# Building the edge-count table of a relational graph network in layer 1 instead of layer 0

### Which function is being tuned?

```python
# x: 3125 x 256, 50000 edges (src, dst, etype), sorted by dst; dst ~ 3125 * u**2, so low nodes have many edges
cnt = zeros(N, 4).at[dst, etype].add(1.0)
inv_deg = 1.0 / maximum(cnt[dst, etype], 1.0)
X = _layernorm(x + x @ W(edge_weight, src, dst))
X0 = X
for l in range(4):                                  # the four layers, 0 to 3
    h = einsum('ni,rio->rno', X, weights[l])        # 4 products of each node
    agg = segment_sum(h[etype, src] * inv_deg[:, None], dst)
    out = agg + X @ roots[l] + biases[l]
    X = elu(layernorm(out) * gamma[l] + beta[l]) + X
return _layernorm(X0 + X)
```

### What was edited?

The windows of the table are taken out of layer 0 and put in front of the first 16 tiles of layer 1. Layer 1 then has no table yet, so it gathers all 25 tiles in the order 0 to 24, with as many blocks and visits as layer 0; layers 2 and 3 use the table as before. The counters that depend on the number of gathered blocks and visits per layer get an offset for the tile 0 of layer 1.

```diff
+HOT = 2
+FIRST_ORDER = tuple(range(NT))
...
-            gathers(0, entry(pool, T_P, 1, NT), 0, 0, 0, T_REL)
+            passes = entry(pool, T_P, 1, NT)
+            gathers(0, passes, 0, 0, 0, T_REL)
+            gathers(1, passes, 0, entry(pool, T_LL + 1, 0, L * NT * CYC), entry(pool, T_LM + 1, 0, MAXV), T_REL)
             passes, begin = entry(pool, T_P1, 1, NT), entry(pool, T_START, 0, CYC - 1)
-            for l in range(1, L):
+            for l in range(HOT, L):
...
                     four(t, last_t, t % 2, w_t + last_t, gb_t + last_t)
                     if t > 1:
                         messages(t - 2, True)
-                    for w in windows_after(t):
-                        edge_pairs(w)
...
-            with pe.Fori(1, L - 1) as l:
+            lm, lg = entry(pe, T_LM + 1, 0, MAXV), entry(pe, T_LG + 1, 0, MAXV)
+            pe.wait_ge(s["tiles_landed"], lg + SLOTS)
+            pe.sem_inc(s["passed"], 1)
+            for t in range(NT):
+                for w in windows_before(t):
+                    edge_pairs(w)
+                aggregate(1, t, lm, lg, True, 0, FIRST_ORDER)
+                if t > 0:
+                    node_products(NT + (t - 1 + NT), t - 1, 2)
+            turn(NT + (2 * NT - 1), NT - 1)
+            node_products(NT + (2 * NT - 1), NT - 1, 2)
+            with pe.Fori(HOT, L - 1) as l:
...
+            windows_out(0)
+            windows_out(1)
+            for t in range(NT):
+                elu_exp(NT + t)
+                transposed(NT + (t + NT), t)
+                rows_out(1, t, t)
+                windows_out(t + 2)
             act.wait_ge(s["adj_saved"], 16 * (NW // WQ))
...
                     layer_norm_elu(0, t - 1, t - 1, end_before, features(t - 1))
-                else:
-                    edge_columns()
-                for w in windows_after(t):
-                    edge_pairs(w)
...
+            edge_columns()
+            lm = entry(dve, T_LM + 1, 0, MAXV)
+            for t in range(NT):
+                for w in windows_before(t):
+                    edge_pairs(w)
+                visits = tile_visits(dve, t)
+                weigh_first(t, visits, lm)
+                if t > 0:
+                    layer_norm_elu(1, t - 1, t - 1, lm + tile_end(t - 1), features(t - 1))
+                weigh_rest(t, visits, lm)
+            layer_norm_elu(1, NT - 1, NT - 1, lm + tile_end(NT - 1), features(NT - 1))
             dve.wait_ge(s["inv_all"], 16)
-            with dve.Fori(1, L - 1) as l:
+            with dve.Fori(HOT, L - 1) as l:
```

More of the change, by code:

```diff
@@ L279, in window_visits, with windows_before @@
             return entry(eng, T_BL + w, 0, NC - 1), entry(eng, T_BH + w, 1, NC), entry(eng, T_BO + w, 0, NW * NC)
-        def windows_after(t):
+        def windows_before(t):
             return range(WINDOWS[t], WINDOWS[t + 1]) if t + 1 < len(WINDOWS) else range(0)
         def loads_of(l, t):
-            return (l - 1) * ((NT + 1) // 2 - t % 2) + (t // 2 + 1)
+            return (l - HOT) * ((NT + 1) // 2 - t % 2) + (t // 2 + 1)
         def tile_visits(eng, t):
@@ L349, in _ @@
                     sp.dma_start(wts[:, l, k, R * D:NB], roots[l, k * P:(k + 1) * P, :]).then_inc(s["ld_w2"], 16)
+            convert(entry(sp, T_LL + 1, 0, L * NT * CYC), entry(sp, T_P, 1, NT), 0)
             passes, begin = entry(sp, T_P1, 1, NT), entry(sp, T_START, 0, CYC - 1)
-            with sp.Fori(1, L) as l:
+            with sp.Fori(HOT, L) as l:
                 convert(entry(sp, l + T_LC, 0, L * NT * CYC), passes, begin)
@@ L691, in dense_product @@
                 pe.wait_ge(s[f"ld_h{t % 2}"], loads_of(l, t) * 16)
-                pe.wait_ge(s["adj_ready"], l * NT + (t + 1 - NT))
+                pe.wait_ge(s["adj_ready"], (l - HOT) * NT + (t + 1))
                 pe.sem_inc(s["passed"], 1)
@@ L732, in first_layer, with aggregate @@
                         messages(t - 2, True)
-                    for w in windows_after(t):
-                        edge_pairs(w)
                 messages(NT - 2, False)
                 messages(NT - 1, False)
-            def aggregate(l, t, lm, lg, behind):
+            def aggregate(l, t, lm, lg, behind, first, place):
                 lo_t, last_t, w_t = tile_visits(pe, t)
                 gb_t = entry(pe, T_GB + t, 0, MAXV)
-                pe.wait_ge(s["y_ready"], l * NT + (NT if t < DT + 2 else PLACE[t - 2] + 1 + NT))
+                pe.wait_ge(s["y_ready"], l * NT + (NT if t < first + 2 else place[t - 2] + 1 + NT))
                 root_product(l, t)
@@ L746, in aggregate @@
                     four(t, c, i, lm + w_t + c, lg + gb_t + c)
-                if t <= PAIRS:
+                if first == DT and t <= PAIRS:
                     for u in range(2 * t - 2, min(2 * t, NT)):
                         dense_product(l, u)
-                if behind and t > DT:
-                    turn(l * NT + (PLACE[t - 1] + NT), t - 1)
+                if behind and t > first:
+                    turn(l * NT + (place[t - 1] + NT), t - 1)
                 with pe.Fori(lo_t + 2 * J, last_t + J, J) as c:
@@ L765, in _ @@
                 for t in range(DT, NT):
-                    aggregate(l, t, lm, lg, True)
+                    aggregate(l, t, lm, lg, True, DT, PLACE)
                     if t > DT:
@@ L777, in _ @@
             for t in range(DT, NT):
-                aggregate(L - 1, t, lm, lg, False)
+                aggregate(L - 1, t, lm, lg, False, DT, PLACE)
         @block.scalar
@@ L893, in blocks_in @@
                 for t in range(2 * k, min(2 * k + 2, NT)):
-                    if l > 1 or t > 1:
-                        act.wait_ge(s["dense_mm"], (l - 1) * NT + (t - 1 if t > 1 else 0))
+                    if l > HOT or t > 1:
+                        act.wait_ge(s["dense_mm"], (l - HOT) * NT + (t - 1 if t > 1 else 0))
                     act.dma_start(adj[:, t % 2, :], adj_rows[t]).then_inc(s[f"ld_adj{t % 2}"], 16)
@@ L909, in windows_out @@
             def windows_out(t):
-                for w in windows_after(t):
+                for w in windows_before(t):
                     window_out(w)
-            windows_out(0)
             for t in range(NT):
@@ L920, in _ @@
                     rows_out(0, t - 1, t - 1)
-                windows_out(t + 1)
             transposed(2 * NT - 1, NT - 1)
             rows_out(0, NT - 1, NT - 1)
+            windows_out(0)
[5 more added lines that the diff above has]
+                windows_out(t + 2)
             act.wait_ge(s["adj_saved"], 16 * (NW // WQ))
@@ L926, in _ @@
             act.dma_start(inv_b, inv_hot.to_broadcast([P, DT * R * P])).then_inc(s["inv_all"], 16)
-            for l in range(1, L - 1):
+            for l in range(HOT, L - 1):
                 layer_in(l)
@@ L1114, in _ @@
             v.tensor_scalar(tabf[:, T_GB:T_GB + NT], tbase[0:1, :], r_(1), float(NCP) / P, ALU.mult, ALU.mult)
-            v.tensor_scalar(tabf[:, T_LM:T_LM + L], iota[0:1, 0:L], r_(5), None, ALU.mult)
-            v.tensor_scalar(tabf[:, T_LG:T_LG + L], iota[0:1, 0:L], r_(7), float(SLOTS), ALU.mult, ALU.mult)
-            row(v.tensor_scalar(tabf[:, T_LL:T_LL + L], iota[0:1, 0:L], r_(7), None, ALU.mult))
+            v.tensor_scalar(tabf[:, T_LM:T_LM + L], iota[0:1, 0:L], r_(5), acc[0:1, 128 + DT:129 + DT], ALU.mult, ALU.add)
             row(v.tensor_scalar(r_(2 + 16), r_(1), float(DT * CYC), None, ALU.mult))
+            row(v.tensor_tensor(r_(3 + 16), r_(2 + 16), r_(6), ALU.add))
+            row(v.tensor_scalar(tabf[:, T_LL:T_LL + L], iota[0:1, 0:L], r_(7), r_(3 + 16), ALU.mult, ALU.add))
+            v.tensor_scalar(tabf[:, T_LG:T_LG + L], tabf[:, T_LL:T_LL + L], float(SLOTS), None, ALU.mult)
             row(v.tensor_scalar(tabf[:, T_LC:T_LC + L], tabf[:, T_LL:T_LL + L], r_(2 + 16), None, ALU.add))
@@ L1428, in layer_norm_elu @@
                 if steps is None:
-                    dve.wait_ge(s["dense_mm"], l * NT)
+                    dve.wait_ge(s["dense_mm"], (l - 1) * NT)
                     summed = dense
```

### Where does the old version spend its time?

How to read it: one execution, slowest core, us unless ns; L and a number is a source line. 1 busy time by engine, 2 the same in 40 slices (tenths; PEclk the granted TensorE clock), 3 DMA queues, 4 the chain that set the end, 5 groups by cost and what they waited for, 6 DMA issues and landing times.

```text
span 2409.5 us, 41670 instructions
## 1 busy us (share of the span) xinstructions
PE 1875.5 (78%) x6754; PEld 1228.8 (51%) x6755; DVE 1334.3 (55%) x4858; ACT 237.9 (10%) x480; POOL 1396.2 (58%) x1511
## 2 busy tenths in 40 slices
PE   3479967777787788868889996788999947778764
PEld 2245544333444445535667663456775625567543
DVE  6683363454555556614456673345566615467776
ACT  2003200000011111100001111000111200000000
POOL 4300047665554546267777774777777567777772
PEclk9589969688888989967899998789999969898888
DMA  5002243233333333445556554455654454455332
GB/s 155 0 1 96 96 140 102 85 105 110 108 104 101 117 101 118 119 155 161 169 182 230 158 154 127 152 171 175 221 189 149 132 195 152 150 177 192 112 118 58
DMA packets 143833, 321.47 MB, mean 133 GB/s; under 512 B 55401, under 2 KB 66779, under 8 KB 143378
## 3 DMA queue, kind: packets, MB, share of 16 engines
q0 software_dynamic: 65664, 179.39, 26.1%
q10 hardware_dynamic: 67046, 128.78, 14.8%
q1 hardware_dynamic: 10972, 11.51, 1.6%
HBM read 253.64 MB, written 65.94 MB: 133 GB/s over the span
## 4 chain that ended last, share of the span: by engine, by line
PE 46%; issue 14%; DVE 14%; POOL 10%; DMA 7%; DVEq 5%; POOLq 1%; ACT 1%; ACTq 0%; SPq 0%
PE acc L670 21%; PE hp L598 11%; POOL space L452 9%; DMA space<-h_rows,idx_now 7%; PE acc L659 3%; PE pw L696 3%; PE pw L634 3%; DVEq L264 2%; PE rowb L679 2%; PE acc L619 2%; DVE S L1389 2%; DVE S L1285 1%; DVE small L1234 1%; DVE S L1402 1%; DVE small L1238 1%
## 5 line engine op out<-in xcount | busy, mean ns | idle before, releaser
L452 POOL DMA_INDIRECT space<-h_rows,idx_now x1368 | 1330.3, 972 | 612.2 <-issue 390.9
L670 PE MATMUL acc<-space,S 128*128 x3432 | 953.8, 425 | 193.1 <-SPq L340 154.6
L670 PEld LDWEIGHTS acc<-space,S 128*128 128x128 f32 x3432 | 674.0, 209 | 418.8 <-issue 321.0
L1402 DVE TENSOR_SCALAR S<-iota,ecol 128x128 f32<-128x128 f32 x1224 | 378.2, 366 | 520.3 <-PE acc L670 409.5
L598 PE MATMUL hp<-held,XT 128*128 128x512 f32 (+1 forms) x800 | 372.5, 609 | 4.7 <-ACT XT L789 4.7
L1389 DVE SCALAR_TENSOR_TENSOR S<-iota,ecol,rowb 128x128 f32<-128x128 f32 x492 | 153.7, 347 | 180.8 <-PE acc L670 164.3
L598 PEld LDWEIGHTS hp<-held,XT 128*128 128x128 f32 x800 | 154.4, 197 | 161.7 <-issue 154.6
L428 POOL COPY idx_now<-idx 128x20 int32 x76 | 19.6, 258 | 298.1 <-DMA h_rows<-hst 297.8
L659 PE MATMUL acc<-held,XT 128*128 128x256 f32 (+1 forms) x388 | 127.5, 460 | 53.9 <-issue 53.9
L800 ACT ACTIVATE hst<-hp 128x512 f32<-128x512 f32 x200 | 119.4, 597 | 482.9 <-PE hp L598 477.6
L659 PEld LDWEIGHTS acc<-held,XT 128*128 128x128 f32 x388 | 83.3, 226 | 101.6 <-issue 92.3
(11 more groups left out here) (329 smaller groups left out, 1330.4 us busy)
## 6 DMA issues: line engine op xcount, KB each, us to landing
h_rows<-hst ACTq DMA_DIRECT2D x100, 512.0 KB, 3.2
space<-h_rows,idx_now POOLq DMA_INDIRECT x1368, 2.8
space<-h_rows ACTq DMA_DIRECT2D x39, 512.0 KB, 4.3
space<-adj_rows ACTq DMA_DIRECT2D x75, 256.0 KB, 4.8
inv_rows<-h_rows ACTq DMA_DIRECT2D x36, 512.0 KB
adj_rows<-space ACTq DMA_DIRECT2D x8, 800.0 KB
x_rows<-X ACTq DMA_DIRECT2D x1, 3200.0 KB, 10.2
held<-x_rows ACTq DMA_DIRECT2D x1, 3200.0 KB, 13.1
```

The costliest lines, as they stand in the source:

```text
L452: pool.indirect_dma_start(ring[:, k, :], None, h_gather, bass.IndirectOffsetOnAxis(ap=idx_now[:, k:k + 1], axis=0)).then_inc(landed[k], 16)
L670: nc.tensor.matmul(accs[t % 2][:, 0:D], S[:, at * J + j, :], ring[:, bass.ds((c + j) % SLOTS, 1), :].rearrange("p a d -> p (a d)"), start= ...
L1402: v.tensor_scalar(S[:, at * J + j, :], iota[:, t * P:(t + 1) * P], dst_c[:, bass.ds(c + j, 1)], inv_c[:, bass.ds(c + j, 1)], ALU.is_equal, ...
```

### How fast was the old version?

| | |
|---|---|
| time, median of 3 | 2403.61 us (2402.93 to 2414.16) |
| the profiled execution's own time | 2411.19 us |
| its span | 2409.5 us |
| TensorE matmul busy | 1875.5 us, 78% |
| VectorE busy | 1334.3 us, 55% |
| GpSimd busy | 1396.2 us, 58% |
| ScalarE busy | 237.9 us, 10% |
| granted TensorE clock, mean | 0.874 |

### What happened to the run time?

Change in run time: +0.58%.

The changed kernel takes 2423.54 us (median of 7 runs, 2417.88 to 2427.53), the kernel before in the runs beside it 2411.29 us. The ratio is 1.0058, with a 95% interval of 1.0034 to 1.0081: about 12 us slower by the medians, where about 10 us less was forecast.

A forecast was written before the change was run, and what follows sets the result against it. The prediction took TensorE and VectorE to set the pace in layer 0 and GpSimd's gathers in layer 1; -112 + 90 + 12, about -10 us, gave 2393 us, with a range of 2358 to 2428.

The forecast's parts named there:

- -112 us in layer 0: Layer 0: removing windows that hold TensorE about 137 us saves most of that, less 15 to 25 us for slower gathers.
- +90 us for the extra gathers in layer 1: Layer 1: 72 more blocks gathered on GpSimd cost 90 us; tile 0 remains gather-bound.
- +12 us of windows that show there: Layer 1, tiles 3 to 15: gathers leave little room for the windows, so 10 to 15 us of them show.
- The strongest counter-case: Layer 1 windows stay mostly serial, 50 us show, layer 0 gains only 100: 2440 us; chance of slower 0.22.
- The likeliest case: Whole kernel faster by over 0.5%, chance 0.46, against 0.32 within and 0.22 slower.

### Why was the prediction wrong?

The forecast was -112 us in layer 0, +90 us for the extra gathers in layer 1, and +12 us of windows that show there: -10 in all, to 2393 us. Measured: -125, +85 and +53, and -1 in layers 2 and 3, which is +12.

- **The main cause of the measured outcome.** In layer 0 the windows cost TensorE and VectorE about 125 us, since those engines set the pace there; layer 0 fell from 714.9 to 590.1 us. In layer 1 the price is 138 us: 85 for the 72 more gathers of tile 0 (layer 1 took 536.7 us with all tiles gathered and the windows put back in layer 0, against 451.6 before), and 53 for windows that are not hidden (589.7 us with them). The price is the larger one.
- **Layer 0, right in mechanism, somewhat too small.** The forecast took the windows to hold TensorE for 137 us in series and took off 15 to 25 us because gathers would then set the pace in the first tiles; in fact 125 us came back. GpSimd's wait on the aggregation fell from 180.0 to 46.5 us.
- **The extra gathers, right.** 90 us were forecast, 85 measured.
- **The step that failed** is the term of 10 to 15 us of windows that show in tiles 3 to 15 of layer 1; it was 53 us. The term was an estimate without a working: it set the windows' time against the gathers' pace as if that time were all that a tile gets longer by. Tiles 0 to 3 did hide their windows, 44 of the 96 visits: with them the store of tile 3 came 2 us later. But from tile 6 to tile 14 the gathers leave 15.0 us for a tile and TensorE and VectorE needed 20.6, with windows of only 3 to 5 visits, and GpSimd's wait on the aggregation in the layer rose from 10.1 to 60.8 us.
- **What made those tiles long.** A window stands between one tile's products and the next tile's root product, so what follows it waits for its last visit. In layer 1 the tile's own table entries are read behind the window, 4 reads on TensorE's queue and 3 on VectorE's; TensorE stood idle for about 2.4 us ahead of each root product, 39.5 us in the 16 windows. Reading them ahead of the window, with nothing else changed, took layer 1 from 589.7 to 567.3 us and the kernel to 2403.14 us, 0.9969 of the time before (0.9952 to 0.9986). In layer 0 of the kernel before, the next tile's entries had been read ahead of the window. The two buffers for a visit's matrices, in which the third visit has to wait, carry another 12.5 us (layer 1 took 577.2 us with four buffers).
- **The rest.** 22 and 12.5 leave about 18 of the 53 us, if the two add up; that they do was not tried. The plain work of the visits is the likely rest: from tile 6 to tile 14 the windows' own matmuls keep TensorE busy for 18.5 us, and at most about 5 us go to a lower granted clock (0.84 against 0.93 without windows). That the rest is just this is read from the trace, and no run shows it by itself. Cutting every window to one visit left 2 us of the 53, and to two visits 20 us, so the cost is not proportional to the visits: the first is free.
- **The strongest counter-case had the mechanism right.** It said that the windows stay mostly serial in layer 1, since they stand between a tile's aggregation and its layer norm, with 50 us that show and a gain of only 100 in layer 0, for 2440 us (its terms add up to 40 us more than before, 2444). The 50 were 53; only the gain was larger, so that the time was 2423.54. That this lies inside the range of 2358 to 2428 is luck: the term that failed was off by 41 us, and the larger gain and the cheaper gathers gave 18 of them back. (8 us of the distance from 2393 are the kernel before: 2411.29 beside the changed kernel, against the 2403.61 that the forecast started from.) The likeliest case had the wrong sign.

### What carries over to other kernels?

Work that is moved under a slower engine is hidden only where the receiving engines' whole chain for a tile, with the moved work and its hand-overs in it, is shorter than that engine's time for the same tile; compare them tile by tile, as an average over the layer hides the tiles that lose. Reads of loop bounds and offsets that stood in the shade of earlier work can come into the open when a wait is put ahead of them; here it paid to move them ahead of the wait (22 us of layer 1). Moving to earlier tiles did not help here, since 16 windows on the first 8 tiles cost as much (591.2 us) as on the first 16 (589.7 us).

### What did the runs show of the hardware?

One read of a table entry into a register, with the arithmetic behind it, held TensorE's queue for about half a microsecond. The rows of that line on TensorE's queue in layer 1 of the changed kernel (ns, least, median and most):

```profile
L266 PEldq TENSOR_LOAD <-tab x153: 295/300/752, 928.2 to 1493.4; - x153
L266 PEldq FUSED_REGOPS  x153: 146/151/173, 928.5 to 1493.7; - x153
```

300 and 151 ns are 0.45 us, so four reads are at least 1.8 us of the 2.4 us that TensorE stands idle behind a window; while it still works off products they cost less: with the reads ahead of the window the 39.5 us of waiting ahead of the root products were gone, and 12.3 us came up ahead of the windows. The Trainium skill, in "DMA: Bandwidth & Descriptors", section "Latency and other measured facts", gives about 600 ns as the floor of such a load; here the trace has 300 ns, and the measurement decides.
